# Expert results finished in place and scattered to the output, rows for experts in four buffers, zeros stored behind the eleventh tile

## The edit

The row that node_update scatters is widened from 256 to 516 values: the normalized row, the node's number plus one, its share, two zeros, and the residual row. Node_update also stores the residual rows to the output. Expert slots are loaded with these rows into four buffers, which lie in memory that earlier stages no longer use. VectorE multiplies each expert's result by the share, mends it and adds the residual, and GpSimd scatters the sums to the output by the node numbers; a slot without a node holds number zero and is left out of the scatter. Combine and its gathers are gone. On TensorE, the transposes of an expert's results stand behind the next expert's widening, and the transposes of the next expert's rows ahead of the narrowing. The loops over experts are written out. The zeros, now of 516 columns, are stored behind the rows of the eleventh tile.

```diff
+HEAD_COLS = DIM + 4
+PACK = HEAD_COLS + DIM
+ZERO_ROWS = 4
...
-    m.d_in = dram("d_in", (TRASH + PAD, DIM))
-    m.d_out = dram("d_out", (TRASH, DIM))
+    m.d_in = dram("d_in", (TRASH + PAD, PACK))
...
-            sp.wait_ge(s["zeros"], 5)
-            total = TRASH * DIM
-            m.zero_stored = 16 * -(-total // (P * 2048))
-            for lo in range(0, total, P * 2048):
-                n = min(P * 2048, total - lo) // 2048
-                sp.dma_start(m.d_in.rearrange("r c -> (r c)")[lo:lo + n * 2048].rearrange("(p c) -> p c", c=2048),
-                             m.zero[0:n, :]).then_inc(m.prepared, 16)
+            def blank_slots():
+                sp.wait_ge(s["zeros"], 5)
+                rows = TRASH + ZERO_ROWS
+                m.zero_stored = 16 * -(-rows // (P * ZERO_ROWS))
+                for lo in range(0, rows, P * ZERO_ROWS):
+                    n = min(P * ZERO_ROWS, rows - lo) // ZERO_ROWS
+                    sp.dma_start(m.d_in[lo:lo + n * ZERO_ROWS, :].rearrange("(p r) c -> p r c", r=ZERO_ROWS),
+                                 m.zero[0:n, :, :]).then_inc(m.prepared, 16)
 
             for n in range(TILES):
                 sp.wait_ge(s["xr"], n + 1)
                 settle(sp, m)
                 sp.dma_start(m.d_xr[n * P:n * P + P, :], xr3[:, n % 4, :]).then_inc(stored_r[n % 4], 16)
+                if n == 10:
+                    blank_slots()
...
-    norms = sb("u_norms", [P, TILES, DIM])
+    pack = sb("u_pack", [P, TILES, PACK])
+    norms = pack[:, :, 0:DIM]
+    x1 = pack[:, :, HEAD_COLS:PACK]
...
                 load_expert(sp, m, a, e, e)
+            for b in range(FOURS):
+                sp.wait_ge(s["x1"], 4 * b + 4)
+                if b < FOURS - 1:
+                    sp.dma_start(a.out[4 * b * P:(4 * b + 4) * P, :].rearrange("(t p) c -> p t c", p=P), x1[:, 4 * b:4 * b + 4, :]).then_inc(s["kept"], 16)
+            full = TILES - 1
+            sp.dma_start(a.out[4 * (FOURS - 1) * P:full * P, :].rearrange("(t p) c -> p t c", p=P), x1[:, 4 * (FOURS - 1):full, :]).then_inc(s["kept"], 16)
+            sp.dma_start(a.out[full * P:NODES, :], x1[0:LAST, full, :]).then_inc(s["kept"], 16)
+            sp.wait_ge(s["kept"], 16 * (FOURS + 1))
...
+            pool.wait_ge(s["packed"], 3)
             pool.wait_ge(s["placed"], 1)
             pool.wait_ge(s["norm"], TILES)
             for n in range(TILES):
                 pool.indirect_dma_start(m.d_in, bass.IndirectOffsetOnAxis(ap=place_all[:, n:n + 1], axis=0),
-                                        norms[:, n, :], None).then_inc(s["scattered"], 16)
+                                        pack[:, n, :], None).then_inc(s["scattered"], 16)
...
-                    act.activation(norms[:, n, :], m.x[:, n, :], ACT.Identity, bias=shift[:, n:n + 1], scale=rs2[:, n:n + 1]).then_inc(s["norm"], 1)
+                    act.activation(norms[:, n, :], x1[:, n, :], ACT.Identity, bias=shift[:, n:n + 1], scale=rs2[:, n:n + 1]).then_inc(s["norm"], 1)
...
-                    dve.scalar_tensor_tensor(out=m.x[:, n, :], in0=hid[:, q, i, :], scalar=rs1[:, n:n + 1], in1=mix(n),
+                    dve.scalar_tensor_tensor(out=x1[:, n, :], in0=hid[:, q, i, :], scalar=rs1[:, n:n + 1], in1=mix(n),
...
-                    dve.bn_stats(st[:, i, :], m.x[:, 4 * b + i, :]).then_inc(s["stats2"], 1)
+                    dve.bn_stats(st[:, i, :], x1[:, 4 * b + i, :]).then_inc(s["stats2"], 1)
...
+            dve.tensor_scalar(pack[:, :, DIM], m.tile_ids[:, :, 0], 1.0, None, ALU.add).then_inc(s["packed"], 1)
...
-            ch.step(dve.tensor_copy(m.slot[:, :], at[:, :]))
-            dve.tensor_tensor(m.share[:, :], best[:, :], kept[:, :], ALU.mult)
-
+            dve.tensor_tensor(pack[:, :, DIM + 1], best[:, :], kept[:, :], ALU.mult).then_inc(s["packed"], 1)
...
-            for stage in (node_update, experts, combine):
+            for stage in (node_update, experts):
```

More of the change, by code:

```diff
@@ L81, in step @@
             settle(self.eng, settled)
[L84 to L98, removed]
 def uses(n, q):
@@ L159, in memory @@
     m.b_mix = sb("b_mix", [1, DIM])
-    m.slot = sb("slot", [P, TILES], I32)
-    m.share = sb("share", [P, TILES])
     m.lane = sb("lane", [P, 1])
@@ L201, in front_memory @@
     m.key_max = sb("key_max", [P, DIM])
-    m.zero = sb("zero", [P, 2048])
+    m.zero = sb("zero", [P, ZERO_ROWS, PACK])
 def back_memory(nc, ctx, m):
@@ L426, in _ @@
             roots(2)
-            pool.memset(m.zero[:, :], 0.0).then_inc(s["zeros"], 1)
+            pool.memset(m.zero[:, :, :], 0.0).then_inc(s["zeros"], 1)
             roots(3)
@@ L1431, in node_update @@
     sb = lambda name, shape, dt=F32: ctx.enter_context(nc.sbuf_tensor(name, shape, dt))
-    s = sem_set(nc, m.sems, "upd", "init row den share out neg_part low_e mixps hid stats1 aggr1 var1 rstd1 turned x1 stats2 aggr2 var2 rstd2 shift norm normps normt logits gex gexed oh posps gate_chain placed scattered")
+    s = sem_set(nc, m.sems, "upd", "init row den share out neg_part low_e mixps hid stats1 aggr1 var1 rstd1 turned x1 stats2 aggr2 var2 rstd2 shift norm normps normt logits gex gexed oh posps gate_chain packed placed kept scattered")
     fetched = [m.sems.enter_context(nc.semaphore(f"upd_fetched{b}")) for b in range(TILES // 4)]
@@ L1493, in _ @@
             pool.memset(go_on[:, :, :], 1.0).then_inc(s["init"], 1)
+            pool.memset(pack[:, :, DIM + 2:HEAD_COLS], 0.0).then_inc(s["packed"], 1)
             pool.wait_ge(s["init"], 2)
@@ L1709, in experts @@
     sb = lambda name, shape, dt=F32: ctx.enter_context(nc.sbuf_tensor(name, shape, dt))
-    s = sem_set(nc, m.sems, "exp", "rows* rowst rowsb up hid down y yt yb stored*")
+    s = sem_set(nc, m.sems, "exp", "blank index rowst rowsb up hid down y yt shared tested mended out stored*")
     w1, w2, b1, b2 = m.w1, m.w2, m.b1, m.b2
-    rows = sb("f_rows", [P, 2, 4, DIM])
-    rowst = sb("f_rowst", [P, 2, CAP])
-    hid = sb("f_hid", [P, FCH, CAP])
-    yt = sb("f_yt", [P, 2, CAP])
-    y = sb("f_y", [P, 2, 4, DIM])
-    WL = 16 * 4
[L1719 to L1724, removed]
+    spare = [t[:, :, :].rearrange("p n c -> p (n c)")[:, 0:8 * PACK].rearrange("p (q j c) -> p q j c", q=2, j=4) for t in (m.xn, m.xnt)]
[4 more added lines that the diff above has]
+    rowst = sb("f_rowst", [P, 2, 2, CAP])
+    hid = sb("f_hid", [P, FCH, CAP])
+    yt = sb("f_yt", [P, 2, 4 * CT])
[3 more added lines that the diff above has]
+    out = sb("f_out", [P, 2, 4, DIM])
+    HUGE = 3.4028234663852886e38
+    WL = 16 * 4
     with nc.Block() as block:
@@ L1728, in _ @@
         def _(sp):
[L1729 to L1743, removed]
@@ L1744, in _ @@
-            over_experts(sp, expert)
-            for e in (EXPERTS - 2, EXPERTS - 1):
-                store(e, e % 2)
+            def load_rows(e):
[7 more added lines that the diff above has]
+            for e in range(2, EXPERTS):
+                sp.wait_ge(s["y"], (e - 1) * 2)
+                load_expert(sp, m, a, e, e % 2)
+                if e + 2 < EXPERTS:
+                    load_rows(e + 2)
@@ L1747, in _ @@
             for q in range(2):
                 sp.wait_ge(s["stored"][q], 64 * (EXPERTS // 2))
+        @block.gpsimd
+        def _(pool):
+            pool.memset(yt[:, :, CAP:4 * CT], 0.0).then_inc(s["blank"], 1)
+            for i, value in enumerate((0.0, 1e4, -1e4)):
+                pool.memset(subst[:, i, :, :], value).then_inc(s["blank"], 1)
+            for e in range(EXPERTS):
+                q = e % 2
+                pool.wait_ge(s["index"], 2 * e + 2)
+                for j, n in enumerate(CTS):
+                    if j % 2 == 0:
+                        pool.wait_ge(s["out"], 2 * e + j // 2 + 1)
+                    pool.indirect_dma_start(a.out, bass.IndirectOffsetOnAxis(ap=index[0:n, q, j:j + 1], axis=0), out[0:n, q, j, :], None,
+                                            bounds_check=NODES - 1, oob_is_err=False).then_inc(s["stored"][q], 16)
@@ L1750, in _ @@
         @block.tensor
         def _(pe):
[L1752 to L1755, removed]
+            def turn_rows(e):
+                pe.wait_ge(landed[e % 4], (e // 4 + 1) * 64)
+                if e >= 1:
                     pe.wait_ge(s["rowsb"], e * 2)
@@ L1768, in expert @@
                                          start=(half == 0), stop=(half == 1))
                     last.then_inc(s["up"], 1)
-                for out in range(2):
+            def narrow(e):
[3 more added lines that the diff above has]
+                        pe.wait_ge(s["y"], 2 * e - 1 + to)
                     for f in range(FCH):
-                        pe.wait_ge(s["hid"], e * FCH + f + 1)
-                        last = pe.matmul(m.bank[4 + out][:, 0:CAP], w2[:, q, f, out * P:out * P + P], hid[:, f, :],
+                        if to == 0:
+                            pe.wait_ge(s["hid"], e * FCH + f + 1)
+                        last = pe.matmul(m.bank[4 + to][:, 0:CAP], w2[:, q, f, to * P:to * P + P], hid[:, f, :],
```

(90 more changed lines are left out.)

10 lines of the change are left out of this document (1 added, 9 removed).

## The program it belongs to

```python
xn = layernorm(x)
x = x + gatv2(xn, edges) + mix(xn)          # graph attention, 4 heads; lambda mixing
h = layernorm(x)
probs = softmax(h @ gate_w + gate_b); idx = argmax(probs); prb = probs[idx]
pos = place of the node among those of its expert; kept = pos < 391
buf[idx, pos] = h                           # empty places hold zeros
ybuf = relu(buf @ w1[e] + b1[e]) @ w2[e] + b2[e]      # 256 -> 1024 -> 256
y = nan_to_num(ybuf[idx, min(pos, 390)] * prb * kept, nan=0, posinf=1e4, neginf=-1e4)
x = x + y
```

## Baseline

| what | value |
|---|---|
| time, median of 3 runs | 1543.99 us (1532.38 to 1544.35) |
| profiled execution | 1535.07 us, its span 1533.0 us |
| TensorE busy | 1186.2 us (77%) |
| VectorE busy | 1033.3 us (67%) |
| ScalarE busy | 863.7 us (56%) |
| GpSimd busy | 784.0 us (51%) |
| 40 to 50 us: moved by DMA | 236 GB/s |
| 1460 to 1500 us: TensorE, VectorE, GpSimd busy | 5.03, 17.48, 16.74 of 40 us |
| 1500 to 1533 us: TensorE, VectorE, GpSimd busy | 0.00, 25.82, 13.86 of 33 us |

### One profiled run, no edit

One profiled execution on the slowest core, in us unless ns is written; L12 is line 12 of the kernel. 1 busy time (PEld: TensorE's weight loads), 2 busy tenths in 40 slices (PEclk: granted clock), 3 DMA queues, 4 the chain that ended last, 5 costly groups with the idle time before them and its releaser, 6 DMA issues. The chain is left out here.

```text
span 1533.0 us, 25022 instructions
## 1 busy us (share of the span) xinstructions
PE 1186.2 (77%) x5749; PEld 857.7 (56%) x5749; DVE 1033.3 (67%) x2176; ACT 863.7 (56%) x3334; POOL 784.0 (51%) x872
## 2 busy tenths in 40 slices
PE   7677568888888888888888898888679808999920
PEld 4345346666666666666666676666446705555510
DVE  5562578899899989999989998999348500000037
ACT  2231017888887878878878888888922302232211
POOL 5000777777777777777777777775051050000034
PEclk9788789999999999999999999999876558999965
DMA  5430667778777777777778777875060022352213
GB/s 150 155 128 1 166 177 191 198 206 201 198 201 199 204 194 195 204 194 194 202 194 204 195 202 197 202 201 139 32 187 1 1 85 67 90 148 83 82 52 94
DMA packets 161308, 230.32 MB, mean 150 GB/s; under 512 B 36484, under 2 KB 134141, under 8 KB 160829
## 3 DMA queue, kind: packets, MB, share of 16 engines
q1 hardware_dynamic: 121284, 124.33, 29.1%
q0 software_dynamic: 37056, 102.46, 26.6%
q10 hardware_dynamic: 2880, 2.66, 0.5%
HBM read 186.36 MB, written 42.99 MB: 150 GB/s over the span
## 5 line engine op out<-in xcount | busy, mean ns | idle before, releaser
L1107 POOL DMA_INDIRECT e_xl<-d_xl,e_idx x704 | 670.6, 953 | 228.5 <-issue 198.1
L1401 ACT ACTIVATE e_prod<-e_xl,e_prod 128x64 f32<-128x64 f32 x2816 | 691.4, 334 | 5.7
L1362 PE MATMUL bank<-e_prod,e_selt 128*128 128x260 f32 x1408 | 362.5, 403 | 53.3 <-ACT e_prod L1401 30.2
L1362 PEld LDWEIGHTS bank<-e_prod,e_selt 128*128 128x128 f32 x1408 | 272.6, 199 | 107.8 <-issue 44.8
L1314 PE MATMUL bank<-e_xr,e_sel 128*128 128x256 bf16 x2112 | 299.0, 279 | 9.1 <-DVE e_sel L1124 7.7
L1319 PE MATMUL bank<-e_xl,ident 128*128 128x256 f32 x704 | 224.1, 401 | 80.5 <-DMA e_xl<-d_xl,e_idx 80.0
L1314 PEld LDWEIGHTS bank<-e_xr,e_sel 128*128 128x128 bf16 x2112 | 208.8, 100 | 84.3 <-issue 10.8
L1149 DVE TENSOR_REDUCE e_score<-e_edge 128x16 f32<-128x1024 f32 x176 | 212.4, 1207 | 0.3
L1319 PEld LDWEIGHTS bank<-e_xl,ident 128*128 128x128 f32 x704 | 108.3, 194 | 106.2 <-DMA e_xl<-d_xl,e_idx 102.4
L1810 DVE COPY f_y<-bank 98x256 f32<-98x256 f32 (+1 forms) x32 | 11.3, 416 | 226.9 <-PE bank L1781 226.9
L1132 DVE TENSOR_TENSOR e_edge<-bank,e_xl 128x512 f32<-128x512 f32 x176 | 119.4, 678 | 27.6 <-PE bank L1319 27.5
(11 more groups left out here) (314 smaller groups left out, 1104.8 us busy)
## 6 DMA issues: line engine op xcount, KB each, us to landing
e_xr<-d_xr SPq DMA_DIRECT2D x176, 192.0 KB
d_hist<-e_acc SPq DMA_DIRECT2D x176, 130.0 KB
e_drow<-d_rel SPq DMA_DIRECT2D x176, 128.0 KB
w_rows<-in_L_ffn_w_dram SPq DMA_DIRECT2D x16, 1024.0 KB, 7.7
e_xl<-d_xl,e_idx POOLq DMA_INDIRECT x704
e_rows<-d_rows SPq DMA_DIRECT2D x22, 192.5 KB
d_xr<-a_xr SPq DMA_DIRECT2D x20, 192.0 KB
d_in<-zero SPq DMA_DIRECT2D x3, 1024.0 KB
```

Of the source, the lines that this page charges most:

```text
L1107: pool.indirect_dma_start(xl[:, q.slot * G + g, :], None, m.d_xl, bass.IndirectOffsetOnAxis(ap=idx[p][:, at:at + 1], axis=0)).then_inc(gat ...
L1362: last = pe.matmul(ps_agg[b], selt[:, b, g, :], flat(prod[:, b, g, :, :]), start=(g == 0), stop=(g == G - 1))
L1401: last = act.activation(prod[:, b, g, h, 0:HEAD], xl[:, q.slot * G + g, h * HEAD:h * HEAD + HEAD], ACT.Copy, scale=prod[:, b, g, h, HEAD:H ...
```

## A guess before measuring

The prediction took the end as bound by a serial tail and the expert stage by TensorE. Tail minus 51 us, order minus 7, wider rows plus 2, zeros minus 2: minus 58 us, to 1486 us, range 1468 to 1501 us.

## Measured

Run time went down by 4.5%.

The time went from 1539.39 us to 1470.15 us, medians of four runs each; the ratio is 0.9554, with an interval of 0.9513 to 0.9595. In the profiled executions the span went from 1533.0 to 1466.2 us, 66.8 us less.

A forecast was written before the change was run, and what follows sets the result against it.

The forecast's parts named there:

- the tail: Program's end: the 67 us behind TensorE become 16 us, for the last expert's two halves and scatters; minus 51 us.
- VectorE's finishing: Expert stage: each expert is finished on VectorE under the next expert's matmuls; only the last, 11 us for two halves, stays.
- The order on TensorE: Expert stage: TensorE's waits for row copies (5.5 us) and biased results (5.9 us) lose their cause; minus 7 us, an estimate.
- The wider rows: Start of expert stage: rows of 2,064 instead of 1,024 bytes make landing and loading the first expert's rows longer; plus 2 us.
- The zeros: Front: 6.5 MB hold the queue for 27 us; four buffers hide 12 tiles; ScalarE's 15.5 us wait mostly moves; minus 2 us.

## Review

### Why the prediction was right, and where its terms were off

The forecast was 1486 us in a range of 1468 to 1501 us; 1470.15 us lies in the range, 2 us above its low end. The direction and the main cause were right; all four terms of the sum were off by 2 to 5 us, three of them the same way.

**The main cause: a serial stage behind TensorE is gone.** In the kernel before, TensorE ended 67.2 us ahead of the program: results were stored, a barrier was met, each node's result was gathered, and VectorE mended ten pairs of tiles, one after the other. With this combining stage left out of the kernel before, the program ended 7.9 us behind TensorE's last transposes: the stage cost 59.3 us. After the change it ends 18.6 us behind them. So 48.6 us of the 66.8 us that the profiles differ come from here, and 10.7 us of what the stage cost were given back, to finish and scatter the last expert's rows. The prediction set this at 51 us; it took the tail as 16 us where it is 18.6 us. The two halves on VectorE took the 11 us that it had counted (10.8 us), and the scatters were counted too short: the first of the last two began 0.9 us behind the addition, the second took 2.16 us to issue and not 1 us, and from there to the end it was 4.0 us and not 3.

**VectorE's finishing is hidden.** The prediction said that the finishing of all experts but the last costs nothing, because it lies under TensorE's matmuls. With the tests and replacements taken out, VectorE's busy time in 150 us of the expert stage fell from 64.0 to 18.1 us, TensorE's stayed at 150.0 us, and the program lost only 6.4 us of tail. VectorE waits 70.1 us for scatters to land, and in that stretch this costs nothing either, since TensorE has no gap there.

**The order on TensorE: the mechanism was right, the term too small.** The prediction named two waits of TensorE, 5.5 us for the row copies and 5.9 us for the biased results, and then counted 7 us of their 11.4 us, with no row that held back the rest. Both waits went but for 0.7 us each, 10.0 us in all, and the expert stage became 11.7 us shorter; with the old order put back into the changed kernel it became 12.2 us longer. So here, on an engine that is busy for all the rest of the stage, the waits whose cause was removed were worth their full length.

**The wider rows cost nothing at the start of the expert stage.** Counted were 2 us more; the stretch from the last scatter to the first row transposes became 1.4 us shorter. Issuing a scatter took 965 ns at 1,024 bytes a row and at 2,064. Why the first loads came sooner was not tried. In the kernel before, the 16 DMA engines were busy for 0.12 and then 0.07 of the time in the last 4.3 us before these transposes, after the change for 0.87 of it in the last 2.8 us, so the last rows then landed with most engines idle.

**The zeros: the mechanism was right, the rate wrong.** The prediction said that twice the zeros, behind the eleventh tile, hold the queue for 27 us, of which four buffers hide 12, so that ScalarE's wait of 15.5 us for stored rows mostly stays and 2 us are won. The wait became 9.2 us, and the front, the time to the attention's first gather, 5.2 us shorter. The 27 us came from the 236 GB/s of the stretch from 40 to 50 us, in which nothing moved for the first 3.5 us (length, busy time and instructions of TensorE's matmuls and weight loads, VectorE, ScalarE and GpSimd, granted clock, share of the DMA engines, GB/s):

```profile
40.00:43.50 3.50, 0.81 (x2) 0.00 (x0) 0.58 (x6) 0.00 (x0) 2.80 (x2) 1.00 0.00 0
```

After the change the first zeros are issued at 62.98 us, and the last ones, issued at 69.0 us, land 14.4 us later: 6.5 MB in 20.4 us, some 316 GB/s beside what other stores moved. 20.4 us less the 12 us that the buffers hide would have been 8.4 us, near the 9.2 us measured. The place is worth much and the bytes cost much: with the zeros put first again the changed kernel waited 23.7 us, its front was 12.4 us longer and its median 14.7 us higher; with only the place changed in the kernel before, and 3.2 MB, the wait was gone, the front 16.9 us and the time 7 to 15 us shorter. Rows stored behind the zeros landed after as much as 11.5 us, where the median of the stored rows is 1.9 us. The page of the Trainium skill on DMA: Bandwidth & Descriptors (section Queues, rings and completion order) says that on each DMA engine descriptors are consumed in the order of their ring; these landings agree.

**The buffers.** The prediction did not price the four row buffers. With two, VectorE's 10.8 us and the loads' 4.9 us stood on the chain of each expert and the program took 1580.19 us in its one run, more than before the change.

**The sum.** The terms were forecast at 58 us and came to 66.8 us between the profiles: the order 4.7 us more, the first loads 3.4 us, the zeros 3.2 us, the tail 2.4 us less, and 0.1 us less for what was not counted (attention 2.8 us longer, node_update 3.2 us shorter, scattering 0.5 us longer). The difference of the medians, 69.2 us, is 2.4 us more than that of the profiles. The other 4.6 us of the 16 us by which the forecast missed are the base: it started from a median of 1543.99 us in three runs, which became 1539.39 us in four.

### What to carry to other kernels

Look for the stretch in which the bounding engine has ended and the program has not, and ask which of its work needs only one group's results; such work can go under the next group's matmuls, and only the last group's share stays. Inputs that it needs until its end are then held longer and need more buffers, or the gain turns into a wait: here two were too few and four enough. Stores that nobody needs soon belong where the buffers behind them can hide the time that they hold the queue, and that time is their size over the rate of a stretch in which they really run.

### What the runs showed of the hardware that was not expected

Node_update took from 103.4 to 115.9 us in the eight profiles. Five of these share its code to the letter and took 103 to 114 us, so a change of code does not explain it. The stretch in the changed kernel and in the kernel before without its combining stage: its length, busy time (instructions) of TensorE's matmuls and weight loads, VectorE, ScalarE and GpSimd, granted clock, share of the DMA engines, GB/s.

```profile
1119.30:1222.80 103.50, 86.59 (x324) 63.60 (x324) 67.50 (x190) 27.66 (x51) 29.57 (x30) 0.70 0.28 92
```

```profile
1123.60:1239.50 115.90, 101.98 (x324) 72.67 (x324) 67.44 (x189) 27.75 (x51) 29.70 (x30) 0.60 0.26 82
```

VectorE, ScalarE and GpSimd are busy for the same time, TensorE for 15 us more on the same 324 matmuls, at a granted clock of 0.60 instead of 0.70. Over the eight profiles the two go together: 103.5 us at 0.70, 105.7 and 105.9 at 0.69, 106.7 at 0.66, 110.4 at 0.62, 113.7 at 0.64, 115.0 and 115.9 at 0.60. That the clock makes the stage longer is read from this and was not tried. TensorE is neither idle nor full in this stage, and the share of it at 1.2 and at 2.4 GHz differs from run to run. What either level is worth shows in two stretches of 6 us of the changed kernel's first widening, same columns:

```profile
1263.00:1269.00 6.00, 6.00 (x10) 3.16 (x11) 0.33 (x2) 1.04 (x2) 0.00 (x0) 0.50 0.78 224
1270.00:1276.00 6.00, 6.00 (x20) 3.48 (x19) 0.00 (x0) 2.89 (x5) 0.00 (x0) 1.00 0.00 0
```

At a granted clock of 0.50 TensorE gets through 10 of these matmuls, at 1.00 through 20. The page of the Trainium skill on TensorE: Matmul & The Clock Gate (section What's actually happening) names two states of the clock, 1.2 and 2.4 GHz, and says that the ratios measured took these two values only; these counts agree, and a granted clock between 0.50 and 1.00 is then a mean of both. It follows that single runs of this kernel can't be compared by their whole time below some 12 us, while its other stages can.
